# Spreading the weights by token over the heads' rows: three bfloat16 parts instead of two float32r parts

## Chip, cores, metric

The kernel runs on one core of a Trainium2 chip. The metric is the device time of one execution in microseconds (us). Engines are named as in the profile: PE is TensorE (PEld its weight loads), DVE VectorE, ACT ScalarE, POOL GpSimd, SP the engine that issues the DMAs.

## The reference, cut to what matters

A layer norm without gain goes into an mLSTM attention and into a gated feed-forward part of hidden size 2048; both are added to the input. Batch is 8, sequence 1024, width 512; there are 8 heads with 32 query/key features and 64 value features.

```python
def step(carry, xs):                       # one token of the mLSTM
    C, n, m = carry
    q_t, k_t, v_t, i_t, f_t = xs
    f_log = jax.nn.log_sigmoid(f_t)
    m_new = jnp.maximum(f_log + m, i_t)
    F = jnp.exp(f_log + m - m_new)
    I = jnp.exp(i_t - m_new)
    C_new = F[..., None, None] * C + (I[..., None] * k_t)[..., :, None] * v_t[..., None, :]
    n_new = F[..., None] * n + I[..., None] * k_t
    ...
xn = _layernorm(x, axis=-1)
x = x + attention(xn, Wq, Wk, Wv, Wog, Wig, big, Wfg, bfg, gamma, Wout)
      + (silu(xn @ w_gate.T) * (xn @ w_up.T)) @ w_down.T
```

## The kernel before

The 8192 tokens are worked on in 32 blocks (`NB`) of 256 tokens (`BLOCK`), each block as two chunks of 128 (`NCH`). The recurrence is computed chunk by chunk in its parallel form: scores inside a chunk by matmuls, and a state (`state`) that is carried on from chunk to chunk. Most float32 products are made of float16 parts: each operand is a high and a low part and the helper `three` (L1117 to L1119) multiplies high by high, high by low and low by high.

Each engine has its own program with a loop over the blocks. The order within a block is written out by hand: after gates, q, k and v come 16 slices of the feed-forward part (`ffn0` to `ffn15`); behind slice j each engine does the attention steps in `AFTER[j]` that are its own, in that order (`DVE_AFTER` for VectorE). The PSUM banks for these steps are taken in the order of `USES`, three banks in turn. Engines wait for each other by semaphores that count up; where VectorE reads its own result it waits for its own semaphore (`own.step` counts an instruction, `own.settle` waits for all so far; `DVE_OWN` is their number in a block).

The steps that matter here, in the order in which they run:

- VectorE works out running sums and maxima of the gates for 8 heads and 256 tokens (L937 to L966); L959 to L961 cast rows of them to float16. Then come the low parts of q and k (L970, L972).
- For each slice, ScalarE takes tanh (L685), VectorE does L980 and L983, ScalarE casts the product to float16 (L689), and GpSimd makes its low part (L555).
- `stack0` to `stack3`: VectorE copies pieces of q and k into stacked tiles (L932, L933), one stack behind each of ffn0 to ffn3. TensorE's score matmuls of es0 (L1268) wait for all of them.
- ScalarE writes the weights by token `we` (L692, 8 heads in rows 0 to 7 and more in rows 32 and 64), and behind ffn3 VectorE (step `wT`) splits rows 0 to 7 into two float32r parts in `we_r` (L997, L999). In VectorE's order `wT` stands ahead of `stack3` and the statistics of the next block (L817).
- Behind ffn4 TensorE (step `wbc`) multiplies `we_r` by the 0/1 matrix `spread` (L1253, one matmul for each group of four heads): each head's weight then stands in that head's 32 feature rows. VectorE multiplies q by it (L1008) and keeps the decay (L1010).
- es0 to es3: TensorE computes the decay exponents (L1262) and scores (L1268), ScalarE the exponential (L702), GpSimd the mask (L562, L565), VectorE the product (L1022). pv0 to pv3 follow them (L1281, L1287, L1229; L1030, L1033 on VectorE).
- `heads0`, behind ffn10 on VectorE, ends in L1078; TensorE's step hoT0 behind ffn11 transposes its result (L1293).

During the setup GpSimd writes `spread` (L489, L492) and clears `we_r` (L494), ahead of its first share of the weights (L503).

Of the kernel before, what the change touches and what calls it, by code (L numbers as in the profile page):

```python
# [16 lines left out]
ALU = mybir.AluOpType  # L17
ACT = mybir.ActivationFunctionType
AX = mybir.AxisListType
F32 = mybir.dt.float32  # L20
F32R = mybir.dt.float32r
F16 = mybir.dt.float16
BF16 = mybir.dt.bfloat16
I32 = mybir.dt.int32

P = 128
# [3 lines left out]
BLOCK = 256  # L30
# [3 lines left out]
NH, DQ, DV = 8, 32, 64  # L34
NG = 2
HG = NH // NG
assert HG == KC
VW = DV + 2
GW = HG * VW
HID = 2048  # L40
NJ = HID // P
GR = 40
# [19 lines left out]
def bank_no(name):  # L62
    return BANK[name]
# [79 lines left out]


START = 1
DVE_OWN = 74


class Count:
# [16 lines left out]
def mlstm_mlp_kernel(nc, x, w_dram, gate_bias, gamma, out):  # L166
    ctx = ExitStack()
    with ctx:
        def sb(name, shape, dt):
            return ctx.enter_context(nc.sbuf_tensor(name, shape, dt))  # L170
# [22 lines left out]

        ident = sb("ident", [P, P], F32)

        spread = sb("spread", [P, NG, P], F32R)
        diag = sb("diag", [P, NH], F32)
        own_head = sb("own_head", [P, GW], F32)
        restart = sb("restart", [NH, BLOCK], F32)
# [22 lines left out]


        xt = sb("xt", [P, KC, 2, BLOCK], F16)
        we_r = sb("we_r", [GR, BLOCK], F32R)

        pair_r = sb("pair_r", [P, NH, P], F16)
        pair_l = sb("pair_l", [P, BLOCK], F16)
# [9 lines left out]
        at, off = {}, 0  # L238
# [40 lines left out]
        tg, lf, ip, bc, mm, wr = (at[n] for n in ("tg", "lf", "ip", "bc", "mm", "wr"))  # L279
        uu, aa = bc, ip  # L280
        we = at["tg"]
        uhl = at["uhl"].bitcast(F16)[:, 0:BLOCK]
        a_hi = at["lf"].bitcast(F16)[:, 0:BLOCK]
        state = at["state"].rearrange("p (g n) -> p g n", g=NG)
# [114 lines left out]
        def bank(name):  # L399
            return work[bank_no(name)]  # L400
# [47 lines left out]
        def _(pool):  # L448
            g = nc.gpsimd
# [3 lines left out]
            def link(ins):  # L453
                own_k[0] += 1
                ins.then_inc(pool_set, 1)
                pool.wait_ge(pool_set, own_k[0])
# [29 lines left out]

            link(g.memset(w_gates[:, :, GR:G_LOW], 0.0))
            link(g.memset(w_gates[:, :, G_LOW + GR:P], 0.0))
            link(g.memset(spread[:, :, :].bitcast(F32), 0.0))  # L489
            spread4 = spread[:, :, :].rearrange("p g (h d) -> p g h d", h=HG)  # L490
            for f in (0, 32):
                link(g.affine_select(out=spread4, in_=spread4.bitcast(F32), compare_op=ALU.not_equal, fill=1.0,  # L492
                                     base=-f, pattern=[[-HG, NG], [-1, HG], [0, DQ]], channel_multiplier=1))
            link(g.memset(we_r[:, :].bitcast(F32), 0.0))  # L494
            link(g.memset(diag[:, :], 0.0))
            for f in (0, 32):
                link(g.affine_select(out=diag[:, :], in_=diag[:, :], compare_op=ALU.not_equal, fill=1.0, base=-f,
# [11 lines left out]
            for f in (64, 96):  # L509
                link(g.affine_select(out=pair_r[:, :, :], in_=pair_r[:, :, :],  # L510
                                     compare_op=ALU.not_equal, fill=1.0, base=-f,
# [28 lines left out]
            with pool.Fori(0, NB) as i:  # L540
                own = Count(pool_own, 8)
# [194 lines left out]
        def _(dve):  # L736
            d = nc.vector
# [186 lines left out]
            with dve.Fori(0, NB) as i:  # L924
                own = Count(dve_own, DVE_OWN)

# [49 lines left out]
                for j in range(NJ):  # L976
# [9 lines left out]
                    for step in DVE_AFTER[j]:  # L986
# [7 lines left out]
                        elif step == "wT":  # L994

                            dve.wait_ge(we_ready, i + 1)
                            own.step(d.tensor_copy(we_r[0:NH, :], we[0:NH, :]))  # L997
                            own.settle(dve, i)
                            d.tensor_tensor(we_r[32:32 + NH, :], we[0:NH, :], we_r[0:NH, :].bitcast(F32),  # L999
                                            ALU.subtract).then_inc(we_split, 1)  # L1000
                        elif step == "mean_var":

# [22 lines left out]
                        elif step.startswith("pv"):  # L1025

                            c, g = k_ // 2, k_ % 2
# [84 lines left out]
        def _(pe):  # L1112
            t = nc.tensor
# [64 lines left out]
            with pe.Fori(0, NB) as i:  # L1178
# [39 lines left out]
                for j in range(NJ):  # L1218

                    name = f"ffn{j}"  # L1220
                    wait_bank(pe, i, name)
                    if j in UNIT_IN:
                        pe.wait_ge(p_ready, START + i * 4 + UNIT_IN[j] + 1)
                    for k in range(KC):
                        if j in UNIT_IN:


                            c, g = UNIT_IN[j] // 2, UNIT_IN[j] % 2
                            mm_ = t.matmul(o_bank[:, k * VW:(k + 1) * VW], pm[:, UNIT_IN[j] % 2, k * P:(k + 1) * P],  # L1229
                                           v[:, c, g * HG + k, :], start=False, stop=(k == HG - 1),  # L1230
                                           skip_group_check=True)
                            if k == HG - 1:
                                mm_.then_inc(pv_full, 1)
                        w = (w_g[:, k, 0, j * P:(j + 1) * P], w_g[:, k, 1, j * P:(j + 1) * P])
                        three(bank(name)[:, 0:BLOCK], w, (xt[:, k, 0, :], xt[:, k, 1, :]), k == 0, k == KC - 1)
                    by_feature(bank(name)[:, BLOCK:2 * BLOCK], w_u.rearrange("p k h f -> p h k f"), j * P, (j + 1) * P).then_inc(work_full, 1)
                    if j >= 2:
                        down(j - 2)
                    for step in AFTER[j]:
                        k = int(step[-1]) if step[-1].isdigit() else 0  # L1240
                        if step in USES:
                            wait_bank(pe, i, step)
                        if step == "wT":
                            pe.wait_ge(we_ready, i + 1)
                            for c in range(NCH):
                                tr = t.transpose(bank(step)[:, c * 72:(c + 1) * 72], we[0:72, c * P:(c + 1) * P],
                                                 ident[0:72, 0:72])
                            tr.then_inc(work_full, 1)
                        elif step == "wbc":

                            pe.wait_ge(we_split, i + 1)
                            for g in range(NG):
                                mm_ = t.matmul(bank(step)[:, g * BLOCK:(g + 1) * BLOCK], spread[0:GR, g, :],  # L1253
                                               we_r[:, :], start=True, stop=True)
                            mm_.then_inc(work_full, 1)
                        elif step.startswith("es"):
                            c, g = k // 2, k % 2
                            span = slice(c * P, (c + 1) * P)

                            pe.wait_ge(pair_ready, i * NCH + c + 1)  # L1260
                            pe.wait_ge(exp_done, START + i * 4 + k)
                            t.matmul(e_bank[:, :], pair_l[:, span], pair_r[:, g * HG:(g + 1) * HG, :], start=True,  # L1262
                                     stop=True).then_inc(e_full, 1)

                            pe.wait_ge(stacks_ready, (i + 1) * 6 * HG)
                            pe.wait_ge(p_ready, START + i * 4 + k)
                            for h in range(HG):
                                mm_ = t.matmul(s_bank[:, h * P:(h + 1) * P], kk[:, g, h, span], qq[:, g, h, span],  # L1268
                                               start=True, stop=True)
                            mm_.then_inc(s_full, 1)  # L1270
                        elif step in ("o0", "o1"):
                            by_token(bank(step)[:, :], k, w_o).then_inc(work_full, 1)
                        elif step.startswith("pv"):
                            c, g = k // 2, k % 2
                            span = slice(c * P, (c + 1) * P)

                            pe.wait_ge(ready_set, 1)
                            pe.wait_ge(qi_ready, i + 1)
                            pe.wait_ge(state_ready, START + i * 5 + (k - 1 if c else 0))
                            pe.wait_ge(num_ready, START + i * 4 + k)  # L1280
                            t.matmul(o_bank[:, 0:GW], qi[:, g, span], state[:, g, :], start=True, stop=False,  # L1281
                                     skip_group_check=True)

                            wait_drained(pe, i, f"v{c}")
                            wait_bank(pe, i, f"st{k}")
                            pe.wait_ge(kt_ready, i + 1)
                            t.matmul(bank(f"st{k}")[:, 0:GW], kt[:, c, g * P:(g + 1) * P],  # L1287
                                     v[:, c, g * HG:(g + 1) * HG, :], start=True,
                                     stop=True).then_inc(work_full, 1)
                        elif step.startswith("hoT"):  # L1290
                            pe.wait_ge(ho_ready, START + i * NCH + k + 1)
                            for n in range(KC):
                                tr = t.transpose(bank(step)[:, n * P:(n + 1) * P], hof[:, n * P:(n + 1) * P],  # L1293
                                                 ident[:, :])
                            tr.then_inc(work_full, 1)
                        elif step == "att0":
                            project(0)
# [37 lines left out]
```

## Time and profile before

| | |
|---|---|
| median of 3 runs | 3110.75 us (3110.28 to 3111.6) |
| time of the profiled execution | 3110.59 us |
| its span, first to last instruction | 3108.9 us |
| PE busy | 3047.3 us, 98% of the span |
| DVE busy | 2347.1 us, 75% |
| ACT busy | 1113.4 us, 36% |
| POOL busy | 781.7 us, 25% |
| mean granted clock of TensorE | 0.998 |

Busy time says how long an engine had work under way. A matmul's own duration is longer than its distance to the next, as they are pipelined; what a matmul costs is read from start to start. The waits are listed by who waited for whom, with the total, the count and the longest.

### The profile page before, as it was taken

What the parts mean: (1) busy time and instruction counts of PE and PEld (TensorE: products, weight loads), DVE (VectorE), ACT (ScalarE), POOL (GpSimd) and SP (SyncE); (2) the same over time, 40 slices, a digit from 0 to 9 for tenths busy, and PEclk for the clock granted to TensorE, in tenths of its full rate; (3) what the DMA queues carried; (4) which work ended last, traced back from release to release, by engine and by line L of the source; (5) the groups of instructions that cost most, each with busy time, mean ns of one, the idle gap of its engine ahead of it and who ended that gap; (6) DMA issues with size and microseconds to landing.
All of it is one profiled execution on the core that took longest, in us unless ns stands there. A gap on an engine that the chain in (4) does not pass through costs nothing.

```text
span 3108.9 us, 62468 instructions
## 1 busy us (share of the span) xinstructions
PE 3047.3 (98%) x22090; PEld 2194.9 (71%) x22090; DVE 2347.1 (75%) x5913; ACT 1113.4 (36%) x2160; POOL 781.7 (25%) x1121
## 2 busy tenths in 40 slices
PE   4999999999999999999999999999999999999999
PEld 2677777777777777777777777777777777777776
DVE  7877777777777777777777777777777777777777
ACT  6333333333323333333333333333233333333332
POOL 4222222222222222222222222222222222222222
PEclk9999999999999999999999999999999999999999
DMA  5000000000000000000000000000000000000000
GB/s 224 8 14 13 13 7 7 13 13 13 13 0 13 13 13 13 7 7 13 13 13 13 7 7 13 13 13 13 0 13 13 13 13 7 7 13 13 13 13 7
DMA packets 20334, 51.09 MB, mean 16 GB/s; under 512 B 1506, under 2 KB 1634, under 8 KB 18274
## 3 DMA queue, kind: packets, MB, share of 16 engines
q1 hardware_dynamic: 20322, 50.95, 4.4%
q8 instruction: 6, 0.10, 0.0%
q14 instruction: 6, 0.05, 0.0%
HBM read 34.16 MB, written 16.78 MB: 16 GB/s over the span
## 4 chain that ended last, share of the span: by engine, by line
issue 73%; POOL 22%; PE 2%; DVE 1%; POOLq 1%; ACT 1%; DMA 0%; SPq 0%; DVEq 0%; ACTq 0%
POOL arena L555 9%; POOL pair_r L545 4%; POOL small L574 3%; POOL arena L565 2%; POOL begun L562 1%; POOL small L462 1%; DVE amax L757 1%; PE work L1154 0%; POOLq L554 0%; DMA arena<-w_v_dram 0%; POOL small L464 0%; POOL small L467 0%; POOL small L460 0%; PE work L1119 0%; ACT weights L611 0%
## 5 line engine op out<-in xcount | busy, mean ns | idle before, releaser
L1117 PE MATMUL work<-xt,weights 128*128 128x256 f16 x4608 | 1256.0, 273 | 0.0
L1119 PE MATMUL work<-xt,weights 128*128 128x256 f16 x4608 | 1256.0, 273 | 0.0
L1118 PE MATMUL work<-xt,weights 128*128 128x256 f16 x4608 | 1255.9, 273 | 0.0
L555 POOL TENSOR_TENSOR arena<-arena 128x256 f16<-128x256 f32 x512 | 359.5, 702 | 1628.2 <-ACT arena L689 1628.2
L689 ACT ACTIVATE arena<-arena 128x256 f16<-128x256 f32 x512 | 213.3, 417 | 1057.8 <-DVE arena L983 1057.8
L1117 PEld LDWEIGHTS work<-xt,weights 128*128 128x128 f16 x4608 | 478.5, 104 | 69.2
L1118 PEld LDWEIGHTS work<-xt,weights 128*128 128x128 f16 x4608 | 450.9, 98 | 69.7
L1119 PEld LDWEIGHTS work<-xt,weights 128*128 128x128 f16 x4608 | 450.8, 98 | 52.3
L1117 PE MATMUL acc<-weights,arena 128*128 128x512 f16 x1024 | 388.1, 379 | 0.5 <-POOL arena L555 0.5
L1118 PE MATMUL acc<-weights,arena 128*128 128x512 f16 x1024 | 388.1, 379 | 0.0
L1119 PE MATMUL acc<-weights,arena 128*128 128x512 f16 x1024 | 388.1, 379 | 0.0
L685 ACT ACTIVATE arena<-work,unscale 128x256 f32<-128x256 f32 x512 | 240.9, 471 | 374.6 <-PE work L1119 374.3
L824 DVE STREAM_TRANSPOSE arena<-arena 32x128 f32<-32x128 f32 x1024 | 309.7, 302 | 31.0
L980 DVE SCALAR_TENSOR_TENSOR arena<-arena,work 128x256 f32<-128x256 f32 x512 | 213.6, 417 | 127.1 <-ACT arena L685 118.9
L545 POOL TENSOR_TENSOR pair_r<-arena,diag 40x1024 f16<-40x1024 f16 x64 | 131.6, 2056 | 486.9 <-DVE pair_l L966 486.9
L1022 DVE SCALAR_TENSOR_TENSOR arena<-s_bank,unscale,arena 128x512 f32<-128x512 f32 x128 | 95.7, 748 | 187.2 <-POOL arena L565 187.2
L983 DVE SCALAR_TENSOR_TENSOR arena<-arena,work 128x256 f32<-128x256 f32 x512 | 215.4, 421 | 17.5
L1117 PE MATMUL work<-weights,xt 128*128 128x512 f16 x512 | 194.1, 379 | 2.4 <-DVE arena L937 1.6
L1118 PE MATMUL work<-weights,xt 128*128 128x512 f16 x512 | 194.0, 379 | 0.0
L1119 PE MATMUL work<-weights,xt 128*128 128x512 f16 x512 | 194.0, 379 | 0.0
L1119 PEld LDWEIGHTS acc<-weights,arena 128*128 128x128 f16 x1024 | 100.2, 98 | 120.8
L1229 PEld LDWEIGHTS o_bank<-arena 128*128 128x128 f32 x1024 | 164.6, 191 | 15.2
(212 smaller groups left out, 4150.7 us busy)
## 6 DMA issues: line engine op xcount, KB each, us to landing
arena<-x_dram SPq DMA_DIRECT2D x33, 512.0 KB, 3.4
out_dram<-arena SPq DMA_DIRECT2D x32, 512.0 KB, 2.8
weights<-w_g_dram SPq DMA_DIRECT2D x4, 1024.0 KB, 13.2
weights<-w_u_dram SPq DMA_DIRECT2D x4, 1024.0 KB, 20.4
arena<-w_d_dram SPq DMA_DIRECT2D x4, 1024.0 KB, 27.2
arena<-w_qk_dram SPq DMA_DIRECT2D x1, 1024.0 KB, 6.3
arena<-w_v_dram SPq DMA_DIRECT2D x1, 1024.0 KB, 8.3
weights<-w_o_dram SPq DMA_DIRECT2D x1, 1024.0 KB, 25.4
```

Source lines behind the costliest of these rows:

```text
L545: g.tensor_tensor(pair_r[0:GR, :, :], uhl[0:GR, c * P:(c + 1) * P].unsqueeze(1).broadcast_to((GR, NH, P)), diag[0:GR, :].unsqueeze(2).broa ...
L555: g.tensor_tensor(hh[:, j % HB, 1, :], tt[:, j % 2, :], hh[:, j % HB, 0, :], ALU.subtract).then_inc(h_ready, 1)
L685: s.activation(tt[:, j % 2, :], bank(f"ffn{j}")[:, 0:BLOCK], ACT.Tanh, scale=unscale[:, sc["g"]:sc["g"] + 1]).then_inc(tanh_done, 1)
L689: s.activation(hh[:, j % HB, 0, :], tt[:, j % 2, :], ACT.Copy).then_inc(h_hi, 1)
L824: d.transpose(dst.rearrange("p (k t) -> p k t", k=KC)[r * 32:(r + 1) * 32, :, tokens], features).then_inc(xn_turned, 1)
L980: own.step(d.scalar_tensor_tensor(out=tt[:, j % 2, :], in0=tt[:, j % 2, :], scalar=1.0, in1=b[:, 0:BLOCK], op0=ALU.add, op1=ALU.mult))
L983: d.scalar_tensor_tensor(out=tt[:, j % 2, :], in0=tt[:, j % 2, :], scalar=HS, in1=b[:, BLOCK:2 * BLOCK], op0=ALU.mult, op1=ALU.mult).then_ ...
L1022: d.scalar_tensor_tensor(out=pm[:, k_ % 2, :], in0=s_bank[:, :], scalar=unscale[:, NS + 3:NS + 4], in1=pm[:, k_ % 2, :], op0=ALU.mult, op1 ...
L1117: t.matmul(dst, w[0], a[0], start=first, stop=False, skip_group_check=True)
L1118: t.matmul(dst, w[0], a[1], start=False, stop=False, skip_group_check=True)
L1119: return t.matmul(dst, w[1], a[0], start=False, stop=last, skip_group_check=True)
L1229: mm_ = t.matmul(o_bank[:, k * VW:(k + 1) * VW], pm[:, UNIT_IN[j] % 2, k * P:(k + 1) * P], v[:, c, g * HG + k, :], start=False, stop=(k == ...
```

## The change

The float32 weights of 8 heads are split into three bfloat16 parts instead of two float32r parts. The parts stand in rows 0, 32 and 64 of a new tile `we_parts` of 72 rows (`we_r` had 40), `spread` becomes bfloat16 and gets its pattern at row 64 too, and the two matmuls of `wbc` run over 72 rows. On VectorE the step `wT` has five instructions instead of two: cast (high part), subtraction, cast (a copy of the middle part in rows 0 to 7), cast (the middle part at row 32), subtraction (the low part at row 64). `rest` and `middle` lie in the tiles of `mm` and `bc`. `DVE_OWN` goes from 74 to 77.

```diff
+WE_ROWS = 72
-DVE_OWN = 74
+DVE_OWN = 77
-        spread = sb("spread", [P, NG, P], F32R)
+        spread = sb("spread", [P, NG, P], BF16)
-        we_r = sb("we_r", [GR, BLOCK], F32R)
+        we_parts = sb("we_parts", [WE_ROWS, BLOCK], BF16)
+        rest, middle = at["mm"], at["bc"].bitcast(BF16)[:, 0:BLOCK]
...
-            link(g.memset(spread[:, :, :].bitcast(F32), 0.0))
+            link(g.memset(spread[:, :, :], 0.0))
-            for f in (0, 32):
-                link(g.affine_select(out=spread4, in_=spread4.bitcast(F32), compare_op=ALU.not_equal, fill=1.0,
+            for f in (0, 32, 64):
+                link(g.affine_select(out=spread4, in_=spread4, compare_op=ALU.not_equal, fill=1.0,
-            link(g.memset(we_r[:, :].bitcast(F32), 0.0))
+            link(g.memset(we_parts[:, :], 0.0))
...
                             dve.wait_ge(we_ready, i + 1)
-                            own.step(d.tensor_copy(we_r[0:NH, :], we[0:NH, :]))
+                            own.step(d.tensor_copy(we_parts[0:NH, :], we[0:NH, :]))
                             own.settle(dve, i)
-                            d.tensor_tensor(we_r[32:32 + NH, :], we[0:NH, :], we_r[0:NH, :].bitcast(F32),
+                            own.step(d.tensor_tensor(rest[0:NH, :], we[0:NH, :], we_parts[0:NH, :], ALU.subtract))
+                            own.settle(dve, i)
+                            own.step(d.tensor_copy(middle[0:NH, :], rest[0:NH, :]))
+                            own.step(d.tensor_copy(we_parts[32:32 + NH, :], rest[0:NH, :]))
+                            own.settle(dve, i)
+                            d.tensor_tensor(we_parts[64:64 + NH, :], rest[0:NH, :], middle[0:NH, :],
                                             ALU.subtract).then_inc(we_split, 1)
...
                             for g in range(NG):
-                                mm_ = t.matmul(bank(step)[:, g * BLOCK:(g + 1) * BLOCK], spread[0:GR, g, :],
-                                               we_r[:, :], start=True, stop=True)
+                                mm_ = t.matmul(bank(step)[:, g * BLOCK:(g + 1) * BLOCK], spread[0:WE_ROWS, g, :],
+                                               we_parts[:, :], start=True, stop=True)
```

## Rows read from the trace of the kernel before

**Rows 1.** The page, part 1: busy us (share) x instructions of each engine.

```profile
PE 3047.3 (98%) x22090; PEld 2194.9 (71%) x22090; DVE 2347.1 (75%) x5913; ACT 1113.4 (36%) x2160; POOL 781.7 (25%) x1121
```

**Rows 2.** The waits: who <- for whom: us in total, times, longest us.

```profile
DVE arena L980 <- ACT arena L685: 118.9, 159, 1.3
...
PE work L1293 <- DVE arena L1078: 8.7, 32, 0.9
...
PE s_bank L1268 <- DVE arena L933: 0.9, 1, 0.9
```

**Rows 3.** Timeline of VectorE, a steady block: start, duration, instruction, [idle before <- releaser].

```profile
1606.80 0.42 DVE L980 SCALAR_TENSOR_TENSOR arena<-arena,work 128x256 f32<-128x256 f32 x1 [0.60 <-ACT arena L685]
```

**Rows 4.** Timeline of TensorE around wbc, the same block.

```profile
1619.96 0.38 PE L1119 MATMUL acc<-weights,arena 128*128 128x512 f16 x1
1620.27 0.50 PE L1253 MATMUL work<-we_r,spread 40*128 40x256 f32 x2
1620.70 0.39 PE L1262 MATMUL e_bank<-pair_r,pair_l 128*128 128x512 f16 x1
1620.92 0.39 PE L1268 MATMUL s_bank<-arena 128*128 128x128 f16 x4
1621.15 0.27 PE L1117 MATMUL work<-xt,weights 128*128 128x256 f16 x1
1621.26 0.27 PE L1118 MATMUL work<-xt,weights 128*128 128x256 f16 x1
```

**Rows 5.** Timeline of VectorE from step wT to the statistics, the same block.

```profile
1617.53 0.28 DVE L997 CAST we_r<-arena 8x256 fp32r<-8x256 f32 x1
1617.84 0.41 DVE L999 TENSOR_TENSOR we_r<-arena,we_r 8x256 fp32r<-8x256 f32 x1
1618.29 0.68 DVE L932 COPY arena<-arena 32x512 f16<-32x512 f16 x1
1618.88 0.28 DVE L933 COPY arena<-arena 32x512 f16<-32x512 f16 x1
1619.20 0.28 DVE L932 COPY arena<-arena 32x512 f16<-32x512 f16 x1
...
1619.93 0.28 DVE L933 COPY arena<-arena 32x512 f16<-32x512 f16 x1
1620.24 0.25 DVE L817 BATCH_NORM_AGGREGATE small<-small 128x2 f32<-128x6 f32 x2
```

**Rows 6.** Timeline of VectorE: the casts to float16 earlier in the block.

```profile
1600.98 0.28 DVE L959 CAST arena<-arena 8x256 f16<-8x256 f32 x1
1601.19 0.28 DVE L960 CAST arena<-arena 8x256 f16<-8x256 f32 x1
1601.50 0.28 DVE L961 CAST pair_l<-arena 8x256 f16<-8x256 f32 x1
```

**Rows 7.** Timeline of GpSimd, the same block.

```profile
1618.14 0.67 POOL L555 TENSOR_TENSOR arena<-arena 128x256 f16<-128x256 f32 x1 [3.49 <-ACT arena L689]
```

**Rows 8.** Timelines of VectorE and TensorE in the first block: stack3 and es0.

```profile
107.99 0.28 DVE L933 COPY arena<-arena 32x512 f16<-32x512 f16 x1
...
108.32 0.40 PE L1268 MATMUL s_bank<-arena 128*128 128x128 f16 x4 [0.92 <-DVE arena L933]
```

**Rows 9.** Timeline of all engines in the first block: heads0 and hoT0.

```profile
144.75 0.95 DVE L1078 SCALAR_TENSOR_TENSOR arena<-arena 128x512 f32<-128x512 f32 x1
...
145.85 0.52 PE L1293 MATMUL work<-ident,arena 128*128 128x128 f32 x3 [0.93 <-DVE arena L1078]
```

**Rows 10.** The same in the steady block of rows 3 to 7.

```profile
1656.66 0.95 DVE L1078 SCALAR_TENSOR_TENSOR arena<-arena 128x512 f32<-128x512 f32 x1
...
1657.76 0.63 PE L1293 MATMUL work<-ident,arena 128*128 128x128 f32 x4 [0.25 <-DVE arena L1078]
```

**Rows 11.** Timeline of GpSimd in the setup.

```profile
8.64 1.04 POOL L492 TENSOR_SCALAR_AFFINE_SELECT spread<-spread 128x256 fp32r<-128x256 f32 x2
...
23.14 8.09 POOL L503 TENSOR_TENSOR weights<-arena,weights 128x2048 f16<-128x2048 f32 x2 [12.25 <-ACT weights L598]
```

## The prediction

> **What bounds the kernel now.** I read the page's first part, then the waits of TensorE, then the timelines of TensorE and VectorE around the changed step. TensorE is busy for 98% of the span [rows 1], so one is tempted to count TensorE time alone. But the list of waits has one entry that comes back in each of the 32 blocks: the transposes of hoT0 (L1293) wait for VectorE's heads0 (L1078), 8.7 us over 32 times; the score matmuls of es0 (L1268) wait for the last stacking copy (L933) once, for 0.9 us [rows 2]. So TensorE sets the rate for most of a block, and up to hoT0 VectorE arrives last. The question is therefore what the change does to VectorE's path, and how much room that path has.
>
> VectorE's path starts from TensorE anew in each block: the first L980 sat idle for 0.60 us until the tanh of ffn0 (L685) came [rows 3], and from there to the stacking copies it runs one instruction behind the other, with handovers of about 0.03 us as in [rows 5].
>
> **The change on TensorE.** Today the step wbc costs this: the last matmul of the group before it starts at 1619.96, the two L1253 start at 1620.27, the next matmul (L1262) at 1620.70 [rows 4]. A 512-column f16 matmul has 0.22 us to the next start (L1262 to L1268, 1620.70 to 1620.92), so wbc takes 1620.70 - 1619.96 - 0.22 = 0.52 us: 0.43 for two float32r matmuls and 0.09 ahead of the first. A 256-column f16 matmul takes 0.11 us from start to start (1621.15 to 1621.26) [rows 4]. No row shows a bf16 matmul; the nearest is that f16 one, of the same width and two bytes too. Two of them are 0.22 us, with nothing ahead if their weights are loaded early as those of f16 are. Saving: 0.52 - 0.22 = 0.30 us a block, 9.6 us in 32 blocks, if TensorE were what counts. Bounds: 0 (bf16 like float32r) and 0.30. The 72 contraction rows in place of 40 change nothing that a row shows: the full 128-row matmuls have the 0.11 us.
>
> **The change on VectorE.** It keeps the first cast (L997) and the last subtraction (L999), and adds between them a subtraction into f32 and two casts to bf16, with waits on its own results. From the rows: L997 to L999 is 0.31 us (1617.53 to 1617.84), L999 to the next instruction 0.45 us (1618.29) [rows 5]. The nearest rows for a cast to two bytes are L959 to L961, 8x256 f32 to f16: each takes 0.28; L960 starts 0.21 after L959, L961 starts 0.31 after L960 [rows 6].
> - added subtraction: 0.45 us (0.42 of work and the handover)
> - cast into the middle part, then the cast to partition 32: 0.31 from start to start, since the second writes another group of 32 partitions, as L961 does and L960 does not (0.21 is the lower bound)
> - that cast, then the dependent subtraction: 0.31, as L997 to L999
> Sum 0.45 + 0.31 + 0.31 = 1.07 us. The VectorE page of the Trainium skill (VectorE: DVE Perf Modes, Two Vector instructions with no wait between them) has the same distinction as a rule: an instruction starts only after all earlier ones are finished when its output begins in another 32-partition quadrant than the last output. By that rule the second cast is a held one; the trace agrees with 0.31 against 0.21. Without it the sum would be 0.97 us.
>
> One thing moves as well. The copy L932 that now follows at 1618.29 takes 0.68 us instead of the usual 0.28 [rows 5]; it starts while GpSimd's L555 runs (1618.14 to 1618.81) [rows 7] and ends 0.16 after it. In the new kernel the middle cast stands at that place, and L932 comes when L555 is over. I let the cast pay the wait and L932 be free of it. Worked through: first cast 1617.53, subtraction 1617.84, middle cast 1618.29 to 1618.97, cast to partition 32 at 1619.00, last subtraction 1619.31 to 1619.73, L932 at 1619.76, L933 at 1619.97 in place of 1618.88, the next L932 at 1620.28 in place of 1619.20. So all that follows is **1.08 us later**. If the cast did not wait for GpSimd, 0.38 (0.59 from L932 to L933, less the usual 0.21) would fall away: 0.70 us. The same page of the Trainium skill (Mode 2×_2P — use both read ports for one tensor) says that a one-source f32 operation in SBUF can use both read ports. Whether it then meets GpSimd as L932 does no row of a cast shows; but the casts' 0.28 us for 256 elements against 0.42 for a two-source operation of the same size [rows 5, 6] is the sign of a doubled rate, and that is why I take 1.08.
>
> **Where the 1.08 us go.** At es0 TensorE needs the last stacking copy. In a steady block that copy (L933) ends at 1620.21 and L1268 starts at 1620.92 [rows 4, 5]: 0.71 us. In the first block L1268 did wait: L933 ended at 108.27 and L1268 started at 108.32 [rows 8]; so handing over takes 0.05 and the slack is 0.66. After TensorE's own saving it is 0.36. The added 1.08 uses it up: TensorE waits 1.08 - 0.36 = 0.72 us there.
>
> Does VectorE catch up before hoT0? The first block answers it, since there it already ran with no slack at es0. From L933's start to L1078's start took 144.75 - 107.99 = 36.76 us in the first block [rows 8, 9] and 1656.66 - 1619.93 = 36.73 in the steady one [rows 5, 10]: the same length, though TensorE stood 0.66 us elsewhere against it. Between them VectorE waits for GpSimd and ScalarE, which themselves wait for VectorE, so nothing on this stretch is timed by TensorE. And from L1268 to L1293 TensorE took 145.85 - 108.32 = 37.53 us in the first block against 1657.76 - 1620.92 = 36.84 [rows 4, 8 to 10]: 0.69 more. So each block pays -0.30 (wbc) + 0.72 (es0) + 0.69 (hoT0, less slack than before) = 1.11 us. The other way of counting: the path from the tanh of ffn0 to hoT0 is all VectorE's and gets 1.08 longer; the TensorE saving beside it is worth nothing. I take 1.08; 32 x 1.08 = 34.6 us. After hoT0 the first block shows no more waits of TensorE [rows 2], so the rest of a block stays as it is.
>
> What is hidden: the third pattern on GpSimd during the setup, one more of L492's two, which take 1.04 us together; GpSimd idles for 12.25 us ahead of L503 afterwards [rows 11]. Priced at nothing; without that cover 0.5 us once. The middle of the added steps stays ahead of wbc itself: the last subtraction ends at 1619.73, wbc is due at 1619.96 + 0.22 = 1620.18.
>
> Sum against the profiled execution: 3110.6 + 34.6 = **3145.2 us** (its span is 3108.9; its time lies 0.2 under the median of the runs shown, which I leave aside).
>
> **Rivals.**
> 1. TensorE is what counts (the faster side). If the 0.27 us at hoT0 were a fixed start of its f32 transposes and no arrival of VectorE, and the added VectorE work stayed under the 0.36 us of room at es0, only the shorter wbc would remain: 3110.6 - 9.6 = 3101.0. For it: 98% busy [rows 1]. Against: in the first block, with VectorE later, that wait is 0.93 us [rows 9], and I count 1.08 against 0.36. Chance 0.04.
> 2. VectorE catches up between es0 and hoT0, at one of the 159 times when it waits for a tanh (118.9 us in all [rows 2]). Then only es0 pays: -0.30 + 0.72 = 0.42 a block, 13.4 us: 3124. Against: the equal 36.7 us. Chance 0.06.
> 3. The middle cast does not wait for GpSimd: 0.70 a block, 22.4 us: 3133. Chance 0.12.
> 4. No difference: the added steps fall into idle time of VectorE, and the 0.30 us saved on TensorE is waited away at hoT0: 3110.6. Against: no idle time from ffn0 to es0. Chance 0.02.
> The forecast with its neighbours has 0.76. It includes handovers of 0.1 us more after two unfinished instructions (3.2 us) and other meetings with GpSimd up to 1.3 us a block (41.6 us: 3152). The rule against such a change stands in the Trainium skill as well (VectorE: DVE Perf Modes, Rules for kernel authors): keep the number of VectorE operations low, as each has its own flush. By that three more operations lose whatever the matrix side gains; the rows of the casts agree, each 0.28 for 256 elements.
>
> **How the numbers follow.** Range: 3132 (takes in rival 3) to 3152 (1.3 us a block). Outside it lie rivals 1, 2 and 4 and a little above. Measured can be told from no change from about 0.2%, 6.2 us: faster 0.04, within 0.02, slower 0.94.
>
> **What would show it.** Right: L1253's successor as two matmuls 0.11 us apart, with a 0.22 us step to the next; the five VectorE instructions over about 2.2 us; L1268's wait for L933 in all 32 blocks, some 0.5 to 0.7 us each; L1293's wait at 0.9 us in each block instead of 8.7 / 32 = 0.27. Wrong: waits at es0 but hoT0 unchanged (rival 2), a middle cast of 0.28 us (rival 3), no wait at es0 (rival 1). My price also fails if the new casts run at another rate than f32 to f16.

## The result, and the profile after

| | before | after |
|---|---|---|
| median | 3111.25 us (3110.28 to 3111.6, 5 runs) | 3144.98 us (3144.67 to 3146.39, 5 runs) |
| span of the profiled execution | 3108.9 us | 3142.9 us |
| ratio after / before | | 1.011, 95% interval 1.0096 to 1.0124 |

The changed kernel is 33.7 us slower. On the page of after, part 1, TensorE and VectorE have moved by little: TensorE's busy time is 4.8 us less than in [rows 1], VectorE's 28.1 us more.

```profile
PE 3042.5 (97%) x22090; PEld 2191.1 (70%) x22090; DVE 2375.2 (76%) x6009; ACT 1108.0 (35%) x2160; POOL 782.3 (25%) x1122
```

The waits of after (who <- for whom: us in total, times, longest us) answer [rows 2]. L982 is the old L980, L1300 the transposes of hoT0 (old L1293), L1085 the old L1078, L1275 the score matmuls (old L1268), L935 the stacking copy (old L933).

```profile
DVE arena L982 <- ACT arena L687: 118.7, 159, 1.3
...
PE work L1300 <- DVE arena L1085: 29.0, 32, 1.0
...
PE s_bank L1275 <- DVE arena L935: 18.9, 32, 0.9
```

TensorE's wait at es0 came once and now comes in each block, and the one at hoT0 went from 8.7 to 29.0 us. The timeline of TensorE in a steady block of after answers [rows 4] and [rows 10]; the last line is from a block later.

```profile
1636.52 0.38 PE L1126 MATMUL acc<-weights,arena 128*128 128x512 f16 x1
1636.73 0.38 PE L1260 MATMUL work<-we_parts,spread 72*128 72x256 bf16 x2
1636.95 0.38 PE L1269 MATMUL e_bank<-pair_r,pair_l 128*128 128x512 f16 x1
1637.92 0.40 PE L1275 MATMUL s_bank<-arena 128*128 128x128 f16 x4 [0.59 <-DVE arena L935]
...
1675.42 0.41 PE L1300 MATMUL work<-ident,arena 128*128 128x128 f32 x2 [0.91 <-DVE arena L1085]
...
1732.11 0.38 PE L1126 MATMUL acc<-weights,arena 128*128 128x512 f16 x1
```

From the last matmul before wbc to L1269 it is now 0.43 us where it was 0.74: wbc became 0.31 us shorter. From L1269 to L1275 it is 0.97 instead of 0.22, a stall of 0.75. (The list of waits counts 0.59 of it, 18.9 / 32: it starts only where L1269's own 0.38 us end.) From L1275 to L1300 it is 37.50 instead of 36.84, 0.66 more. Sum: -0.31 + 0.75 + 0.66 = 1.10 us a block. The block's length says the same: 1732.11 - 1636.52 = 95.59 us, against 94.49 from 1619.96 [rows 4] to this line of before:

```profile
1714.45 0.38 PE L1119 MATMUL acc<-weights,arena 128*128 128x512 f16 x1
```

32 x 1.10 = 35.2 us; the first gates matmul of the profiled executions started 1.0 us earlier in after (73.6 against 74.6 us), which leaves 34.2 against the spans' difference of 34.0. The two timelines of VectorE and GpSimd at that place answer [rows 5] and [rows 7]:

```profile
1633.77 0.42 DVE L985 SCALAR_TENSOR_TENSOR arena<-arena,work 128x256 f32<-128x256 f32 x1
1634.11 0.27 DVE L999 CAST we_parts<-arena 8x256 bf16<-8x256 f32 x1
1634.41 0.41 DVE L1001 TENSOR_TENSOR arena<-arena,we_parts 8x256 f32<-8x256 f32 x1
1634.86 0.67 DVE L1003 CAST arena<-arena 8x256 bf16<-8x256 f32 x1
1635.56 0.28 DVE L1004 CAST we_parts<-arena 8x256 bf16<-8x256 f32 x1
1635.88 0.42 DVE L1006 TENSOR_TENSOR we_parts<-arena 8x256 bf16<-8x256 f32 x1
1636.33 0.29 DVE L934 COPY arena<-arena 32x512 f16<-32x512 f16 x1
...
1637.89 0.25 DVE L819 BATCH_NORM_AGGREGATE small<-small 128x2 f32<-128x6 f32 x2
```

```profile
1634.72 0.67 POOL L557 TENSOR_TENSOR arena<-arena 128x256 f16<-128x256 f32 x1 [3.49 <-ACT arena L691]
```

The first cast to the statistics (L819) took 3.78 us, against 2.71 in [rows 5]: 1.07 more. The middle cast (L1003) takes 0.67 us in place of 0.28, and ends 0.14 us after GpSimd's L557; the copy behind it is free of it. It does so in every block, as the view of its line shows (min/median/max in ns):

```profile
L1003 DVE CAST arena<-arena x32: 666/668/673, 105.4 to 3068.7; 8x256 bf16<-8x256 f32 x32
```

### The profile page after: what moved, and what is told of

The parts are those of the page before. It is cut to its first block, busy times and chain, and to the rows that moved or that the text cites. A ratio compares the mean times of both kernels' runs of the same rounds, so it can differ in the third digit from the quotient of the medians.

```text
span 3142.9 us, 62630 instructions
## 1 busy us (share of the span) xinstructions
PE 3042.5 (97%) x22090; PEld 2191.1 (70%) x22090; DVE 2375.2 (76%) x6009; ACT 1108.0 (35%) x2160; POOL 782.3 (25%) x1122
## 4 chain that ended last, share of the span: by engine, by line
issue 74%; POOL 22%; PE 2%; DVE 1%; POOLq 1%; ACT 1%; DMA 0%; SPq 0%; DVEq 0%; ACTq 0%
POOL arena L557 9%; POOL pair_r L547 4%; POOL small L576 3%; POOL arena L567 2%; POOL begun L564 1%; POOL small L464 1%; DVE amax L759 1%; PE work L1161 0%; POOLq L556 0%; DMA arena<-w_v_dram 0%; POOL small L466 0%; POOL small L469 0%; POOL small L462 0%; ACT weights L613 0%; PE work L1126 0%
## 5 line engine op out<-in xcount | busy, mean ns | idle before, releaser
L557 POOL TENSOR_TENSOR arena<-arena 128x256 f16<-128x256 f32 x512 | 360.0, 703 | 1628.7 <-ACT arena L691 1628.7
L982 DVE SCALAR_TENSOR_TENSOR arena<-arena,work 128x256 f32<-128x256 f32 x512 | 213.6, 417 | 126.8 <-ACT arena L687 118.7
L985 DVE SCALAR_TENSOR_TENSOR arena<-arena,work 128x256 f32<-128x256 f32 x512 | 215.3, 421 | 17.5
```

Of the source, the lines that this page charges most:

```text
L557: g.tensor_tensor(hh[:, j % HB, 1, :], tt[:, j % 2, :], hh[:, j % HB, 0, :], ALU.subtract).then_inc(h_ready, 1)
L982: own.step(d.scalar_tensor_tensor(out=tt[:, j % 2, :], in0=tt[:, j % 2, :], scalar=1.0, in1=b[:, 0:BLOCK], op0=ALU.add, op1=ALU.mult))
L985: d.scalar_tensor_tensor(out=tt[:, j % 2, :], in0=tt[:, j % 2, :], scalar=HS, in1=b[:, BLOCK:2 * BLOCK], op0=ALU.mult, op1=ALU.mult).then_ ...
```

## The experiments

The prediction has two parts that can be tried alone: TensorE's half is worth nothing, and VectorE's half is the whole loss. The first two experiments take one half each. Each experiment was timed beside the kernel before, whose median lay between 3109.5 and 3111.3 us in the different sets; so a difference between two kernels of different sets is uncertain by one or two us. The length of a steady block in the two traces is free of that. The code is shortened to the lines that matter, and `...` marks what is left out.

**TensorE's half alone** (two parts, VectorE's two steps, but bf16):

```diff
-        spread = sb("spread", [P, NG, P], F32R)
+        spread = sb("spread", [P, NG, P], BF16)
-        we_r = sb("we_r", [GR, BLOCK], F32R)
+        we_r = sb("we_r", [GR, BLOCK], BF16)
...
```

> The kernel before with bf16 in place of float32r, but still two parts and two VectorE steps; the third part is left out, so the weights carry fewer bits. This is the TensorE half of the change alone. Theory (VectorE's path from ffn0 to hoT0 sets the block): wbc is 0.30 us shorter, hoT0 waits 0.30 us longer, so 3111, the time of before. Rival (TensorE's work counts): 3111.2 - 32 x 0.30 = 3101.6.

Measured: 3111.17 us, before 3110.52; ratio 1.0, interval 0.9991 to 1.0009. In its trace, waits and timeline of TensorE:

```profile
PE work L1293 <- DVE arena L1078: 12.0, 32, 0.9
```

```profile
1618.66 0.38 PE L1119 MATMUL acc<-weights,arena 128*128 128x512 f16 x1
1618.97 0.39 PE L1253 MATMUL work<-we_r,spread 40*128 40x256 bf16 x2
1619.29 0.39 PE L1262 MATMUL e_bank<-pair_r,pair_l 128*128 128x512 f16 x1
```

What wbc saves, hoT0 waits. But wbc saved only 0.11 us here (0.63 from L1119 to L1262 instead of 0.74), not 0.30. The 0.09 ahead of the step stayed, and so did 0.1 behind it. The expectation was right on the time and wrong on that; more below.

**VectorE's half alone** (float32r parts and matmuls as before, three added steps whose results nobody reads):

```diff
                             own.settle(dve, i)
+                            own.step(d.tensor_tensor(rest[0:NH, :], we[0:NH, :], we_r[0:NH, :].bitcast(F32),
+                                                     ALU.subtract))
+                            own.settle(dve, i)
+                            own.step(d.tensor_copy(middle[0:NH, :], rest[0:NH, :]))
+                            own.step(d.tensor_copy(we_spare[32:32 + NH, :], rest[0:NH, :]))
+                            own.settle(dve, i)
                             d.tensor_tensor(we_r[32:32 + NH, :], ...
```

> The kernel before with its two float32r parts and matmuls, and the three added VectorE steps between its two, their results written to a spare tile that nobody reads. This is the VectorE half alone. Theory: the same 1.1 us a block as the whole change, 3145, since the shorter wbc is worth nothing. Rival (the shorter wbc is worth its 0.30 us in the changed kernel): 3145 + 9.6 = 3154.6. At es0 both expect a wait of about 0.75 - 0.30 = 0.45 us a block.

Measured: 3145.10 us, ratio 1.0111 (1.0095 to 1.0126), the changed kernel's time without its matmuls. Waits of TensorE:

```profile
PE work L1301 <- DVE arena L1086: 28.4, 32, 1.0
...
PE s_bank L1276 <- DVE arena L935: 8.8, 32, 0.7
```

The wait at es0 is less than half of after's 18.9 us, since TensorE comes there later; the time is the same. From start to start the stall at es0 is 0.43 us in a steady block, near the expected 0.45. So the wait at es0 isn't a cost to be added to that at hoT0: TensorE has to meet VectorE at hoT0 anyway, and what it doesn't wait at es0 it spends in wbc.

**Order on VectorE**, the changed kernel with stack3 first:

```diff
+DVE_AFTER[3] = ["stack3", "wT", "mean_var"]
```

> The changed kernel with stack3 ahead of wT in VectorE's order. The last subtraction then comes about 2.0 us later and the stacks 2.0 us earlier: no wait at es0, but one of some 1.2 us at wbc, and the score matmuls start 0.4 us later than in the changed kernel. Theory (only VectorE's sum of work up to hoT0 counts): 3145, with hoT0 waiting 0.4 us less than the 1.07 of the changed kernel. Rival (the wait before es0 is a cost of its own): 3145 + 32 x 0.44 = 3159.

Measured: 3153.72 us, ratio 1.0139 (1.0123 to 1.0154): 8.7 over the changed kernel, between the two expectations. Waits of TensorE, then the timeline of VectorE and that of GpSimd in a steady block:

```profile
PE work L1261 <- DVE we_parts L1007: 44.6, 32, 3.1
PE work L1301 <- DVE arena L1086: 11.8, 31, 0.4
```

```profile
1638.35 0.42 DVE L986 SCALAR_TENSOR_TENSOR arena<-arena,work 128x256 f32<-128x256 f32 x1
...
1639.33 0.79 DVE L935 COPY arena<-arena 32x512 f16<-32x512 f16 x1
...
1641.63 0.28 DVE L1004 CAST arena<-arena 8x256 bf16<-8x256 f32 x1
1641.95 0.28 DVE L1005 CAST we_parts<-arena 8x256 bf16<-8x256 f32 x1
...
1642.71 0.25 DVE L820 BATCH_NORM_AGGREGATE small<-small 128x2 f32<-128x6 f32 x2
```

```profile
1639.30 0.67 POOL L558 TENSOR_TENSOR arena<-arena 128x256 f16<-128x256 f32 x1 [3.49 <-ACT arena L692]
```

The wait moved from es0 to wbc and hoT0 still waits, so hoT0 still ends the path. The same VectorE instructions, L986 to L820, take 4.36 us here and 4.12 in after (L985 at 1633.77 to L819 at 1637.89): a copy that starts just after the start of GpSimd's L558 takes 0.79 us, 0.5 more than its 0.29, where the middle cast had lost 0.39; the rest of the 0.24 us lies in longer steps from one instruction to the next. 32 x 0.24 = 7.7 of the 8.7 us. The middle cast, away from GpSimd, takes 0.28 us.

**hoT0 later on TensorE** in the kernel before:

```diff
-... "ffn11", "hoT0", "ffn12", "st3", ...
+... "ffn11", "ffn12", "hoT0", "st3", ...
-AFTER[11] = ["hoT0", "turn12", "turn13"]
-AFTER[12] = ["pv3", "o1", "center1"]
+AFTER[11] = ["turn12", "turn13"]
+AFTER[12] = ["hoT0", "pv3", "o1", "center1"]
```

> The kernel before with TensorE's transposes of hoT0 one feed-forward slice later (behind ffn12). Theory (the 0.41 us between the last matmul and hoT0 beyond the usual distance is a real arrival of VectorE): they go, 3111.2 - 32 x 0.31 to 0.41 = 3098 to 3101. Rival 1 of the prediction (a fixed start of f32 transposes): it comes back at the new place, 3111.

Measured: 3130.49 us, ratio 1.0063 (1.0049 to 1.0077). Neither: slower by 20 us. The wait at hoT0 is gone, so it was no fixed start, but its list of waits has a new one:

```profile
PE work L1117 <- DVE arena L983: 28.8, 32, 1.5
```

The three PSUM banks go round by the order of `USES`; with ffn12 ahead of hoT0, o1 gets the bank that ffn12 has just filled, and waits for VectorE's L983 of ffn12 to empty it. The lateness of VectorE is the same, TensorE meets it elsewhere.

**One cast less on VectorE**, the changed kernel with the high part written by ScalarE:

```diff
...
+                        s.activation(we_parts[0:NH, :], wr[0:NH, :], ACT.Exp)
                         s.activation(we[0:72, :], wr[0:72, :], ACT.Exp).then_inc(we_ready, 1)
-                            own.step(d.tensor_copy(we_parts[0:NH, :], we[0:NH, :]))
-                            own.settle(dve, i)
```

> The changed kernel with its first cast taken off VectorE: ScalarE writes the high part itself by a second exponential of the same rows straight into bf16. VectorE's path is one cast shorter, 0.30 us (L999 to L1001). Theory (each us of VectorE work ahead of hoT0 is a us of the block): 3145 - 32 x 0.30 = 3135. Rival (the handovers and the meeting with GpSimd, not the number of steps, make the price): within 2 us of 3145.

Measured: 3133.52 us, 11.5 below the changed kernel. In the traces a steady block is 0.33 us shorter, near the expected 0.30. The price goes by the steps on VectorE.

**Two groups of turns behind heads0**, the changed kernel:

```diff
+DVE_AFTER[7] = ["turn02", "turn03"]
+DVE_AFTER[9] = ["scale0"]
+DVE_AFTER[13] = ["turn10", "att0", "scale1"]
+DVE_AFTER[14] = ["heads1", "turn11"]
```

> The changed kernel with two groups of VectorE's turns for the next block (turn10, turn11, 8 transposes, 2.7 us) moved from ahead of heads0 to places behind it where VectorE idles. Theory: hoT0's wait of 1.07 us a block goes and es0's 0.75 stays, 3145 - 32 x 1.0 = 3112, about the time of before with all of the change in it. Rival: as with hoT0 moved on TensorE, the lateness only shows up at another wait, and 3125 or more remains.

Measured: 3114.14 us, ratio 1.0015 (1.0006 to 1.0025). Of TensorE's waits in the blocks only that at es0 is left:

```profile
PE s_bank L1279 <- DVE arena L939: 18.7, 32, 0.9
```

So 30.8 of the changed kernel's us lay in the path to hoT0, and were given back by moving work that hoT0 doesn't need. The same move alone was not run in the kernel before, which had a wait at hoT0 to lose as well; so this doesn't say that the change has become free.

**The statistics behind stack3 too**, in the changed kernel and in the one before. Besides the merging (L817, step `mean_var`) they have a first step `stats` (L812, 1.29 us), which so far stands behind stack2, ahead of wT:

```diff
+DVE_AFTER[2] = ["stack2"]
+DVE_AFTER[3] = ["wT", "stack3", "stats", "mean_var"]
...
                         elif step == "mean_var":
+                            own.settle(dve, i)
+                            own.step(d.tensor_scalar(small[:, 104:112], half_pow[:, :], EPS, None, ALU.add))
                             means()
```

> As e10, and the statistics of the next block (two instructions, 1.3 us) moved behind stack3, with one tiny extra VectorE operation between the statistics and their merging. Theory: es0's wait goes too, and the 0.30 us of the shorter wbc is at last worth something: 3145 - 32 x (1.07 + 0.75) = 3087. Rival (a wait turns up elsewhere): over 3100.

> The kernel before with the same reordering. Theory: its wait at hoT0 goes, 3111 - 32 x 0.41 = 3098. The difference from e8 is then TensorE's side of the change alone: 9.6 us in favour of the three bf16 parts. Rival (the three parts still cost something on VectorE, or TensorE's saving is not real): e8 is no faster than this.

Measured: the changed kernel reordered 3123.24 us (1.0043, 1.0029 to 1.0057), the kernel before reordered 3099.01 us (0.9965, 0.9952 to 0.9979). The second is as expected, the first is not: the rival, a wait elsewhere. Waits of TensorE in the changed kernel reordered, and the timeline there:

```profile
PE work L1302 <- DVE arena L1030: 17.2, 32, 0.9
```

```profile
1638.79 0.69 DVE L1030 TENSOR_TENSOR arena<-arena 128x512 f32<-128x512 f32 x1
...
1639.63 0.68 PE L1302 MATMUL work<-arena 128*128 128x264 f32 x2 [0.54 <-DVE arena L1030]
```

L1030 is kT (L1015 before), the keys that TensorE needs in pv0. The statistics, moved behind stack3, still stand ahead of kT, and TensorE, no longer held up at es0, now meets VectorE there. This pair can't price TensorE's half, since one of the two waits and the other doesn't. **The pair that can**: both without waits, with two parts each.

> The reordered kernel before (3099) with bf16 in place of float32r in its two parts; the third part is left out, as in the first experiment. VectorE's steps are those of the reordered kernel before. Theory: the bf16 matmuls, worth nothing in the first experiment, are now worth their 0.31 us a block, 3099 - 9.9 = 3089. Rival (nothing is gained by the shorter wbc in any order): 3099.

Measured: 3096.44 us (0.9953, 0.9939 to 0.9967): 2.6 below the reordered kernel before, not 9.9. (The two are of different sets; by its trace a steady block is 0.10 us shorter, 3.2 us in 32.) No wait that comes back in the blocks is in its list; the matmuls themselves are the reason. The views of L1261, their line, in it:

```profile
L1261 PEld LDWEIGHTS work<-we_r,spread x64: 92/94/95, 107.0 to 3024.0; 40*128 40x128 bf16 x64
L1261 PE MATMUL work<-we_r,spread x64: 269/274/279, 107.0 to 3024.1; 40*128 40x256 bf16 x64
its engine sat idle before it (us, times) until:
  issue: 13.6, 32
```

The weight loads come late: 13.6 us of idle time of the load unit in 32 blocks, the same as before the change, and now with bf16. In the changed kernel there is one such entry in all, in the first block. What differs is that its operands have 72 rows and not 40. **Rows and type apart**, both on the reordered two-part kernels, the operands padded with zero rows:

```diff
-        we_r = sb("we_r", [GR, BLOCK], ...)
+        we_r = sb("we_r", [72, BLOCK], ...)
-                                ... spread[0:GR, g, :],
+                                ... spread[0:72, g, :],
```

> The reordered kernel with two bf16 parts (3096.4), its two wbc operands padded with zero rows from 40 to 72; nothing else, the third part is still left out. In its trace wbc kept 0.10 us ahead of the first matmul and 0.20 us for the second instead of 0.11. Theory (the number of rows does that: weights of 40 rows are not loaded ahead, those of 72 are): 0.19 us a block, 3096.4 - 6.1 = 3090.3. Rival (something else about the step, its wait on a semaphore for one): 3096.4, and the 0.10 us stays ahead of it.

> The reordered kernel before (3099) with its float32r operands padded to 72 rows, the type unchanged. Theory (rows and type are separate prices): the 0.19 us go here too and about 0.1 us for the type stays, 3099 - 6.1 = 3093. Rival (float32r weights are never loaded ahead, whatever their rows): 3099. If every float32r matmul of 256 columns takes 0.21 us by itself: 3099 - 3.1 = 3096.

Measured: bf16 with 72 rows 3089.25 us (0.9932, 0.9919 to 0.9946), float32r with 72 rows 3089.73 us (0.9934, 0.992 to 0.9947). Timeline of TensorE in the float32r one, then in the bf16 one:

```profile
1609.04 0.38 PE L1127 MATMUL acc<-weights,arena 128*128 128x512 f16 x1
1609.07 0.59 PE L1261 MATMUL work<-we_r,spread 72*128 72x256 f32 x2
1609.50 0.39 PE L1270 MATMUL e_bank<-pair_r,pair_l 128*128 128x512 f16 x1
```

```profile
1609.00 0.38 PE L1127 MATMUL acc<-weights,arena 128*128 128x512 f16 x1
1609.21 0.38 PE L1261 MATMUL work<-we_r,spread 72*128 72x256 bf16 x2
1609.43 0.38 PE L1270 MATMUL e_bank<-pair_r,pair_l 128*128 128x512 f16 x1
```

From L1127 to L1270 it is 0.46 us in float32r and 0.43 in bf16, against 0.74 [rows 4] with 40 rows in float32r and 0.63 with 40 rows in bf16. With 72 rows the type is worth 0.03 us a block; the rows alone are worth 0.28 in float32r and 0.20 in bf16. By the blocks of the traces it is the same: 94.15 us in the reordered kernel before, 94.05 with bf16, 93.87 and 93.84 with 72 rows. bf16 with 72 rows came out as expected (3090.3). For float32r all three expectations were too high: 3093, 3096 and 3099 against 3089.7.

**All three parts without the loss**: the high part by ScalarE, and more of VectorE's work moved.

```diff
...
+AFTER[2] = ["stack2"]
+AFTER[3] = ["wT", "stack3"]
+AFTER[4] = ["wbc", "es0", "kturn0", "kturn1"]
+AFTER[5] = ["o0", "kturn2", "kturn3", "kT", "stats", "mean_var"]
+AFTER[6] = ["es1", "pv0", "xn0", "turn00", "xn1"]
+AFTER[7] = ["turn01", "turn02"]
+AFTER[9] = ["scale0"]
+AFTER[11] = ["hoT0", "turn03", "turn10"]
+AFTER[15] = ["hoT1", "turn13", "xT0", "xT1"]
+DVE_AFTER[13] = ["turn11", "att0", "scale1"]
+DVE_AFTER[14] = ["heads1", "turn12"]
...
```

> All three bf16 parts, the high part by ScalarE, and more of VectorE's work moved behind the steps that TensorE waits for: the next block's statistics behind kT (in the reordered changed kernel TensorE waited for kT 0.8 us a block), its norm one or two slices later, and four turns in place of two behind heads0. Theory: no wait of TensorE is left in a block, 3088, under both kernels. Rival: another wait for VectorE appears, now late in the block where the turns were moved to, over 3095.

Measured: 3089.02 us, ratio 0.9929 (0.9915 to 0.9943). It has the three bf16 parts and is 22 us faster than the kernel before and 56 faster than the changed one. But it is no faster than the reordered kernel with two float32r parts padded to 72 rows (3089.73), which needs none of the three added VectorE steps. So the 22 us come with the order and the 72 rows, not with the third part. Its list has no wait of TensorE for VectorE in the steady blocks; VectorE is busier than in either:

```profile
PE 3035.4 (98%) x22090; PEld 2194.5 (71%) x22090; DVE 2401.6 (78%) x6009; ACT 1128.1 (37%) x2192; POOL 753.8 (24%) x1122
```

## Why the prediction was right, and where it was not

The forecast was 3145.2 us, the median 3144.98. Step by step:

- **What bounds the kernel.** Right, and shown by the two halves: TensorE's half alone 3111.2, VectorE's half alone 3145.1. The path from ffn0 to hoT0 is VectorE's. hoT0's wait moved elsewhere or vanished when TensorE's or VectorE's order was changed, so it was a real arrival.
- **VectorE's price.** 1.08 us predicted, 1.07 measured from the first cast to the statistics, 1.10 in the block. The middle cast's meeting with GpSimd's L555 was the uncertain part, and it takes 0.67 us as worked out; rival 3, by which it would not wait, is out. The rule on the second cast held too: L1003 to L1004 can't show it, as the first of them waits for GpSimd, but with stack3 first the pair runs away from GpSimd and starts 0.32 us apart (1641.63 and 1641.95), not 0.21.
- **Where it goes.** Predicted -0.30, 0.72, 0.69; measured -0.31, 0.75, 0.66. Rival 2, that VectorE catches up before hoT0, is out: from the statistics to the transposes it is 37.53 us (1637.89 to 1675.42), against 37.52 (1620.24 [rows 5] to 1657.76 [rows 10]), though TensorE's L1275 started only 0.03 us behind L819, where before L1268 had started 0.68 behind L817. VectorE's 118.9 us of waits for a tanh are 118.7 now.
- **TensorE's saving: the size right, a step wrong.** The prediction put the 0.30 down to the type (two matmuls as quick as f16 ones, weights loaded early "as those of f16 are") and wrote that "the 72 contraction rows in place of 40 change nothing that a row shows". The runs show it the other way round: with 40 rows bf16 still has 0.09 us ahead of it and saves 0.11 in all; with 72 rows float32r saves 0.28. The number came out since the change makes both steps at once: that was luck. It did no harm to the forecast, as the saving is worth nothing there. The trace of before could have raised the doubt. Apart from hoT0's, which wait for VectorE, the only weight loads that the unit idled for until "issue" in every block were those of wbc, the only ones in a block with 40 rows. Transposes of f32 with 72 rows (L1246) had such idle time once. Line, shape, count | busy us, mean ns | idle us before them:

```profile
L1253 PEld LDWEIGHTS work<-we_r,spread 40*128 40x128 f32 x64 | 9.4, 185 | 13.6 <-issue 13.6
L1246 PEld LDWEIGHTS work<-ident,arena 72*128 72x128 f32 x64 | 9.0, 142 | 6.4 <-issue 0.4
```

- **Rival 1**, that the shorter wbc counts, is false for this kernel and true for one in which VectorE has room: there the matmul side is worth 3099.01 - 3089.25 = 9.76 us, with two bf16 parts padded to 72 rows.
- **The setup** at nothing: consistent, the changed kernel's first gates matmul was no later.

The expectations that missed did so in three ways. Two moved one deadline and met the next (o1's bank; kT), a wait for VectorE that had not been in the list while TensorE was held up ahead of it. Three had the wrong reason for the matmuls' price: the half with bf16 alone (its saving, not its time), its reordered form, and float32r with 72 rows. One, stack3 first, left out that another instruction would meet GpSimd.

## What to carry to other kernels

An engine that is busy for 98% of the time can still be set by another one at a single step. Look for a wait that comes back in every round, and count added work on the engine it waits for; here a saving on the busy engine upstream of that step was worth nothing until the wait was gone. The first block, which here ran with another lateness, is a free experiment on who follows whom. After each deadline that is cleared, expect the next one, and move work to behind the last.

## What the runs showed of the hardware

- **40 rows cost time on TensorE where 72 did not.** Two matmuls with 40 rows among matmuls with 128 took 0.28 us (float32r) or 0.20 us (bf16) more than the same ones padded with zeros to 72 rows. With 40 rows the weight load started only with its own matmul (idle time of 0.42 us until "issue"), and the next one was late too. The Trainium skill (TensorEngine Tiling (Array Packing), When to Use Tiling) names contractions of at most 64 rows as those for which the array can be split into row tiles; 40 lies below that bound and 72 above. That such a bound holds the early load back would fit the numbers, but it is not shown: no run here looked for the point between 40 and 72, nor for the reason.
- **float32r costs nearly nothing at 72 rows and 256 columns**: 0.03 us for two matmuls against bf16, though its weight load takes 191 ns and that of bf16 98.
- **A VectorE cast or copy that meets a GpSimd subtraction ends after it**: a cast of 8x256 from f32 to bf16 took 0.67 us instead of 0.28, in all 32 blocks, when it started during the subtraction, and ended 0.14 us after it; an f16 copy took 0.79 instead of 0.29. Not every VectorE instruction does so: in the kernel before, the 32x128 transposes of L824 take 0.30 us whether they start during L555 or not. The Trainium skill (VectorE: DVE Perf Modes, Mode 2×_2P — use both read ports for one tensor) lets a one-source f32 operation in SBUF, as this cast is, use both read ports; the measured 0.28 for 256 elements against 0.42 for a two-source one agrees.
